# Attention mix with the turned probabilities as weights, and a column of ones among the values

## What was changed

The mix takes the turned probabilities of one head, one chunk as weights (96 keys by 32 queries, every fourth column of `prob_t`), and that head's eight value columns and a column of ones as nine moving columns. The chunk picks the strip of 32 columns of the array, and so the 32 output rows. Nine columns of the result hold a head's mix and its sum, with tokens as rows, so that VectorE divides and adds straight from PSUM. The reduction of the probabilities, its spreading and small matmuls, ScalarE's copy of the mix and the four transposes of it are gone. A block's mix goes from 16 matmuls to 64. The values are stored with a ninth column of ones per head, in the padded DRAM copy too; GpSimd sets the ones at the start. `prob` has one buffer in place of two, the mix of a block comes two blocks later in TensorE's list, VectorE copies g = 0 and 3, ScalarE g = 1 and 2 at the block's end, and the side work shares one PSUM bank in place of two.

```diff
-        vpad = [nc.dram_tensor(f"v_padded{b}", (S + 2 * W, D), f32).ap() for b in range(B)]
+        vpad = [nc.dram_tensor(f"v_padded{b}", (S + 2 * W, HEADS * VD), f32).ap() for b in range(B)]
...
-        vsb = sb("vsb", [P, TILES, D])
-        vwin = sb("vwin", [KEYS, 3, CHUNKS // 2, D])
+        vsb = sb("vsb", [P, TILES, HEADS, VD])
+        pad_row = sb("pad_row", [W, HEADS, VD])
+        vwin = sb("vwin", [KEYS, 3, CHUNKS // 2, HEADS * VD])
...
-        prob = sb("prob", [P, 2, HG, CPB, KEYS])
+        prob = sb("prob", [P, HG, CPB, KEYS])
         prob_t = sb("prob_t", [KEYS, 2, HG, CPB * P])
-        sums = sb("sums", [P, 2, HG, CPB])
-        sums_h = sb("sums_h", [P, HG, CPB, HG])
-        omix = sb("omix", [P, CPB * P])
         rsum = sb("rsum", [P, HEADS])
-        att = sb("att", [P, D])
...
-        S_BANK, TURN_BANK, O_BANK, PICK_BANK = 0, 4, 6, 7
-        SUM_COL = D * HG - HEADS
-
-        SIDE_RUN, SIDE_ATTN = (6, 7), (PICK_BANK, O_BANK)
-        ON_PICK, ON_O = (PICK_BANK,) * 2, (O_BANK,) * 2
+        S_BANK, TURN_BANK, SIDE_BANK, O_BANK = 0, 4, 6, 7
+
+        SIDE_RUN, SIDE_ATTN = (SIDE_BANK, O_BANK), (SIDE_BANK, SIDE_BANK)
...
+            sp.wait_ge(pad_set, 3)
             for b in range(B):
                 for at in (0, S + W):
-                    sp.dma_start(vpad[b][at:at + W, :], zero[0:W, :]).then_inc(v_padded, 16)
+                    sp.dma_start(vpad[b][at:at + W, :], pad_row[:, :, :].rearrange("p h n -> p (h n)")).then_inc(v_padded, 16)
...
+            pool.memset(pad_row[:, :, 0:HD], 0.0).then_inc(pad_set, 1)
+            pool.memset(pad_row[:, :, HD:VD], 1.0).then_inc(pad_set, 1)
+            pool.memset(vsb[:, :, :, HD:VD], 1.0).then_inc(pad_set, 1)
...
                 u = blk * HG + g
                 s.wait_ge(mx_ready, u + 1)
-                if blk >= 2:
-                    s.wait_ge(prob_turned, u - 2 * HG + 1)
-                    s.wait_ge(sum_ready, blk - 1)
+                if blk:
+                    s.wait_ge(prob_turned, u - HG + 1)
                 for c in range(CPB):
-                    last = s.activation(prob[:, blk % 2, g, c, :], ps[:, S_BANK + g, c * KEYS:(c + 1) * KEYS], ACT.Exp,
+                    last = s.activation(prob[:, g, c, :], ps[:, S_BANK + g, c * KEYS:(c + 1) * KEYS], ACT.Exp,
                                         bias=nmx[:, g, c:c + 1])
                 last.then_inc(prob_ready, 1)
...
-            def copy_mix(blk):
-
-                s.wait_ge(o_ready, blk + 1)
-                if blk:
-                    s.wait_ge(mix_turned, blk)
-                s.activation(omix[:, :], ps[:, O_BANK, :], ACT.Copy).then_inc(omix_ready, 1)
-
-            def side_copies(blk):
+            def first_side(blk):
 
                 if blk == 5:
                     copy_half(A_B1, 1, 0, SIDE_ATTN)
+                if blk in (7, 8):
+                    queries(1, blk - 7, SIDE_ATTN)
+                if blk == 9:
+                    copy_half(R1B0, 0, 0, SIDE_ATTN)
+
+            def second_side(blk):
+
+                if blk == 5:
                     copy_half(A_B1, 1, 1, SIDE_ATTN)
                 if blk in (7, 8):
-                    queries(1, blk - 7, ON_PICK)
-                    keys(1, blk - 7, ON_O)
-                if blk == 9:
-                    copy_half(R1B0, 0, 0, ON_PICK)
+                    keys(1, blk - 7, SIDE_ATTN)
+                if blk == 10:
+                    copy_half(R1B0, 0, 1, SIDE_ATTN)
 
             def attn_block(blk):
 
-                if blk >= 1:
-                    copy_prob(blk - 1, 1)
-                    copy_prob(blk - 1, 2)
-                if blk >= 2:
-                    copy_mix(blk - 2)
-                if blk == 11:
-                    copy_half(R1B0, 0, 1, ON_PICK)
-                if blk < BLOCKS:
-                    exp(blk, 0)
-                if blk >= 1:
-                    copy_prob(blk - 1, 3)
-                side_copies(blk)
-                if blk < BLOCKS:
-                    for g in range(1, HG):
-                        exp(blk, g)
+                for g in range(HG - 1):
+                    exp(blk, g)
+                first_side(blk)
+                exp(blk, HG - 1)
+                copy_prob(blk, 1)
+                copy_prob(blk, 2)
+                second_side(blk)
...
+                if blk and g == 0:
+                    pe.wait_ge(turned_by_act, 2 * blk)
+                if blk and g == 1:
+                    pe.wait_ge(turned_by_dve, 2 * blk)
+                if g == 2:
+                    pe.wait_ge(turned_by_dve, 2 * blk + 1)
+                if g == 3:
+                    pe.wait_ge(turned_by_act, 2 * blk + 1)
                 for c in range(CPB):
-                    last = pe.transpose(ps[0:KEYS, TURN_BANK + u % 2, c * P:(c + 1) * P], prob[:, blk % 2, g, c, :], ident)
+                    last = pe.transpose(ps[0:KEYS, TURN_BANK + u % 2, c * P:(c + 1) * P], prob[:, g, c, :], ident)
                 last.then_inc(prob_turned, 1)
 
             def mix(blk):
 
                 b, t = blk // TILES, blk % TILES
-                pe.wait_ge(turned_by_dve, blk + 1)
-                pe.wait_ge(turned_by_act, 3 * (blk + 1))
+                pe.wait_ge(turned_by_dve, 2 * (blk + 1))
+                pe.wait_ge(turned_by_act, 2 * (blk + 1))
                 if blk:
-                    pe.wait_ge(omix_ready, blk)
+                    pe.wait_ge(x2_ready, blk)
                 else:
                     pe.wait_ge(q_taken, 2)
                 if t % HALF == 0:
                     pe.wait_ge(vwin_in[t // HALF], 16 * 3 * (b + 1))
-                for c in range(CPB):
-                    for g in range(HG):
-                        last = pe.matmul(ps[g * W:(g + 1) * W, O_BANK, c * P:(c + 1) * P],
-                                         vwin[:, (2 * b + t // HALF) % 3, t % HALF * CPB + c, g * W:(g + 1) * W],
-                                         prob_t[:, blk % 2, g, c * P:(c + 1) * P], start=True, stop=True)
+                for g in range(HG):
+                    for h in range(HG):
+                        col = (g * HG + h) * VD
+                        for c in range(CPB):
+                            probs = prob_t[:, blk % 2, g, c * P:(c + 1) * P].rearrange("k (q h) -> k h q", h=HG)
+                            last = pe.matmul(ps[c * W:(c + 1) * W, O_BANK, col:col + VD], probs[:, h, :],
+                                             vwin[:, (2 * b + t // HALF) % 3, t % HALF * CPB + c, col:col + VD],
+                                             start=True, stop=True)
                 last.then_inc(o_ready, 1)
 
-            def block_sums(blk):
-
-                pe.wait_ge(sums_h_ready, blk + 1)
-                if blk:
-                    pe.wait_ge(att_ready, blk)
-                for c in range(CPB):
-                    last = pe.matmul(ps[c * W:(c + 1) * W, PICK_BANK, SUM_COL:SUM_COL + HEADS], sel, sums_h[:, :, c, :],
-                                     start=True, stop=True)
-                last.then_inc(sums_turned, 1)
-
-            def turn_mix(blk):
-
-                pe.wait_ge(omix_ready, blk + 1)
-                if blk:
-                    pe.wait_ge(att_ready, blk)
-                heads = omix[:, :].rearrange("p (q h) -> p h q", h=HG)
-                for h in range(HG):
-                    at = h * (D - HD)
-                    last = pe.transpose(ps[:, PICK_BANK, at:at + D], heads[:, h, :], ident)
-                last.then_inc(mix_turned, 1)
-
...
+            def first_side(blk):
 
                 if blk == 5:
...
                     turn_half(A_B1, 1, 0, SIDE_ATTN)
...
+                if blk == 6:
+                    pe.wait_ge(half_copied, 2 * A_B1 + 2)
+                    value_proj(A_B1, 1, 0, SIDE_ATTN)
+                if blk == 7:
+                    pe.wait_ge(v_ready, 4)
+                    query_proj(1, 0, SIDE_ATTN)
+                if blk == 8:
+                    pe.wait_ge(k_ready, 3)
+                    query_proj(1, 1, SIDE_ATTN)
+                if blk == 9:
+                    pe.wait_ge(k_ready, 4)
+                    turn_half(R1B0, 0, 0, SIDE_ATTN)
+                if blk == 11:
+                    pe.wait_ge(half_copied, 2 * R1B0 + 2)
+                    logits(R1B0, 0, SIDE_ATTN)
+                if blk == 12:
+                    pe.wait_ge(logits_taken, 3)
+                    ranks(2, SIDE_ATTN)
+
+            def second_side(blk):
+
+                if blk == 5:
+                    pe.wait_ge(half_copied, 2 * A_B1 + 1)
                     turn_half(A_B1, 1, 1, SIDE_ATTN)
                 if blk == 6:
...
+                    pe.wait_ge(v_ready, 3)
                     value_proj(A_B1, 1, 1, SIDE_ATTN)
                 if blk in (7, 8):
...
                     pe.wait_ge(q_taken, blk - 4)
...
+                    key_proj(1, blk - 7, SIDE_ATTN)
+                if blk == 10:
                     pe.wait_ge(half_copied, 2 * R1B0 + 1)
...
+                    turn_half(R1B0, 0, 1, SIDE_ATTN)
...
```

(145 more changed lines are left out.)

## The computation

```python
x = x + 0.5 * _L0_ffn_ref(_layernorm(x, axis=-1), ...)
x = x + _L0_attn_ref(_layernorm(x, axis=-1), ...)
x = x + 0.5 * _L0_ffn_ref(_layernorm(x, axis=-1), ...)
# inside _L0_attn_ref, with h, w = 16, 32 and d = 8
scores = jnp.einsum('bcxhd,bcyhde->bcxhey', cq, ck3).reshape(b, s, h, 3 * w)
...
probs = jax.nn.softmax(scores.astype(jnp.float32), axis=-1).astype(hidden_states.dtype)
cp = probs.reshape(b, nc, w, h, 3, w)
cv3 = _chunk3(v.reshape(b, nc, w, h, d))
attn = jnp.einsum('bcwhpd,bcdhep->bcwhe', cp, cv3).reshape(b, s, h, d)
```

## Where the time went without the edit

| | before |
|---|---|
| time, median of 3 runs | 418.72 us (418.36 to 420.22) |
| the profiled execution's own time | 419.17 us |
| its span in the profile | 417.4 us |
| TensorE busy (matmuls; weight loads) | 367.9 us, 88%; 339.3 us, 81% |
| VectorE busy | 292.6 us, 70% |
| ScalarE busy | 237.0 us, 57% |
| GpSimd busy | 180.7 us, 43% |
| mean granted TensorE clock | 0.951 of full speed |

### Its profile

One profiled execution on the slowest core, in us unless ns is written; L12 is line 12 of the kernel. 1 busy time (PEld: TensorE's weight loads), 2 busy tenths in 40 slices (PEclk: granted clock), 3 DMA queues, 4 the chain that ended last, 5 costly groups with the idle time before them and its releaser, 6 DMA issues.

```text
span 417.4 us, 12060 instructions
## 1 busy us (share of the span) xinstructions
PE 367.9 (88%) x3820; PEld 339.3 (81%) x3820; DVE 292.6 (70%) x810; ACT 237.0 (57%) x562; POOL 180.7 (43%) x196
## 2 busy tenths in 40 slices
PE   7889999999989976958867796768999969999997
PEld 6889999999979864746646575657989969999996
DVE  4976865665885436887886789797587626875565
ACT  1233466666655557757757785784555636665332
POOL 2557176003762487532193201781006706700472
PEclk9699999999999989779996998899999989999999
DMA  8981124232432461100170000111023323422232
GB/s 236 380 333 52 52 89 120 80 82 72 116 83 77 116 132 53 51 2 2 53 152 2 2 2 9 52 54 38 27 69 110 91 75 90 138 75 57 70 78 76
DMA packets 42723, 35.95 MB, mean 86 GB/s; under 512 B 4784, under 2 KB 38960, under 8 KB 42416
## 3 DMA queue, kind: packets, MB, share of 16 engines
q1 hardware_dynamic: 37040, 22.23, 17.7%
q0 software_dynamic: 5344, 12.59, 11.4%
q10 hardware_dynamic: 288, 0.44, 0.4%
HBM read 19.84 MB, written 15.40 MB: 84 GB/s over the span
## 4 chain that ended last, share of the span: by engine, by line
PE 61%; DVE 18%; issue 7%; POOL 4%; ACT 4%; DMA 4%; ACTq 0%; DVEq 0%; POOLq 0%
PE ps L674 23%; PE ps L658 23%; DVE sums L1129 4%; PE ps L723 4%; POOL expert_rows L331 3%; ACT prob L480 2%; PE ps L641 2%; DVE nmx L1125 2%; PE ps L593 2%; PE ps L704 2%; PE ps L739 1%; PE ps L762 1%; DVE act L1075 1%; DVE x L1160 1%; DMA x<-x_in 1%
## 5 line engine op out<-in xcount | busy, mean ns | idle before, releaser
L674 PE MATMUL ps<-w,act 128*128 (+1 forms) x992 | 134.4, 279 | 2.3 <-DVE act L1075 1.6
L453 ACT ACTIVATE th<-ps 128x512 f32<-128x512 f32 x124 | 74.0, 597 | 98.1 <-PE ps L658 94.4
L674 PEld LDWEIGHTS ps<-w,act 128*128 128x128 f32 x992 | 122.0, 194 | 4.7 <-DVE act L1075 2.2
L1075 DVE SCALAR_TENSOR_TENSOR act<-th,ps 128x512 f32<-128x512 f32 x124 | 85.1, 686 | 41.4 <-ACT th L453 40.8
L658 PE MATMUL ps<-xt,w1u 128*128 128x128 f32 x736 | 98.9, 278 | 2.9 <-issue 2.7
L343 POOL DMA_INDIRECT got<-expert_out,slot_i x64 | 61.1, 954 | 82.7 <-DMA expert_out<-yall 64.4
L331 POOL DMA_INDIRECT expert_rows<-xn,slot_i x64 | 61.9, 967 | 75.9 <-DVE slot_i L1032 57.7
L658 PEld LDWEIGHTS ps<-xt,w1u 128*128 128x128 f32 x736 | 90.4, 193 | 5.2 <-issue 5.2
L480 ACT ACTIVATE prob<-ps,nmx 128x96 f32<-128x96 f32 x256 | 62.3, 371 | 32.8 <-DVE nmx L1125 32.8
L445 ACT ACTIVATE w1u<-w 128x512 f32 x92 | 58.0, 631 | 22.8 <-issue 18.8
L723 PE MATMUL ps<-cst,prob 128*96 128x128 f32 x256 | 45.3, 315 | 21.7 <-ACT prob L480 20.2
(11 more groups left out here) (90 smaller groups left out, 354.6 us busy)
## 6 DMA issues: line engine op xcount, KB each, us to landing
xrow<-expert_rows SPq DMA_DIRECT2D x92, 64.0 KB
expert_out<-yall SPq DMA_DIRECT2D x20, 256.0 KB
vwin<-v_padded POOLq DMA_DIRECT2D x12, 256.0 KB, 7.0
expert_rows<-zero SPq DMA_DIRECT2D x2, 1472.0 KB, 12.6
w<-w1t SPq DMA_DIRECT2D x1, 2048.0 KB, 12.9
w<-w2t SPq DMA_DIRECT2D x1, 2048.0 KB, 14.6
expert_rows<-xn,slot_i POOLq DMA_INDIRECT x64
got<-expert_out,slot_i POOLq DMA_INDIRECT x64, 2.5
```

The lines of the kernel that those rows point to most:

```text
L453: s.activation(th[:, k, :], ps[:, H_BANK + k, :], ACT.Tanh, scale=0.5).then_inc(th_ready, 1)
L674: last = pe.matmul(ps[:, Y_BANK + i % 2, 0:D], act[:, i % 2, c * P:(c + 1) * P], w, start=(c == 0), stop=(c == KCH - 1))
L1075: v.scalar_tensor_tensor(act[:, k, :], th[:, k, :], 1.0, ps[:, H_BANK + k, :], ALU.add, ALU.mult).then_inc(act_ready, 1)
```

## A guess before measuring

No engine was taken as full; a loop of waits including VectorE's sums set the attention step. Of 20 us on the chain 13 are kept, five earlier blocks add 2: 418.7 less 15, so 404 us, 394 to 417.

## Measured

Run time went up by 1.2%.

The changed kernel takes 425.95 us (median of 4 runs, 421.03 to 428.58) against 418.54 us before (median of 4): a ratio of 1.0121, 95% interval 1.0063 to 1.0179, so 0.6 to 1.8% slower, or some 5 us; that is less than the 2% from which a time counts as slower here. The ratio is worked out from fast runs alone, without the slow one of 428.58 us, and so is not the quotient of the two medians. The forecast was 404 us, faster.

What follows compares the result with a forecast made beforehand.

Steps and rivals of the forecast that it cites:

- the price of the mix: Attention blocks, TensorE: 128 records a block in place of 32 would cost between 1.2 and 4.8 us; 2 us taken, partly hidden.
- 13 of the 20 us that it saw on the chain: Stretch of ten block steps: about two thirds of the 20 us on the chain of waits would be kept, 13 us.
- The ten steps from the scores of block 5 to those of block 15: Scores at 188.90 to 273.20 us: 8.43 us a block would fall to near 6 us, perhaps 7.2 with side work.
- The gain of the sums: VectorE's sums in the attention blocks: 12.2% of the chain over 114 us, 13.9 us, removed by the change.
- The first five blocks: The five earlier attention blocks, held by the combining of the first layer, would add 2 us of gain.
- the turns of the mix: Attention blocks: turns of the mix take 5.4% of the chain, 6.2 us, removed by the change.
- The rival of the prediction: TensorE's mix: strips don't load side by side, 29 ns a record, mix 3.7 us, kernel about 434 us; slower given 0.11.

## Afterwards

### Why the prediction was wrong

**The main cause of the slowdown is the stream of small matmuls on TensorE.** With the mix done by 16 matmuls in each of the 16 attention blocks in place of 64, all else as changed, the kernel takes 0.9688 of the time before instead of 1.0121: 18 us. About half of that stands in the changed kernel's trace as gaps: TensorE stood still 9.4 us at eight places inside mixes, with no engine or transfer of data as the releaser, against 0.4 us with the 16-matmul mix.

**The gaps are the supply of instructions.** A mix of 64 f32 matmuls is 256 instructions (128 matmul records and 128 weight loads) and runs in 2.11 us. TensorE's list in the trace holds 11,400 instructions (10,328 records and 1,072 of its sequencer), 2,653 more than before, and the instruction queue brings 44 packets of 16,384 bytes, ten more than before: about 260 instructions a packet, so a mix uses up one packet. The Trainium skill ("Runtime: NRT & Kernel Launch", section "Instruction fetch mechanics") says that instructions are refilled in blocks of 256 by a DMA queue while the current ones run, and that crossing a boundary is mostly hidden. The first agrees with the packets here; the second does not hold for this mix, with gaps of 0.4 to 4.5 us. Counted through the changed kernel's trace in the order of their starts, all eight gaps come at instruction 193 or 194 of a block of 256, and each ends 2.2 to 2.7 us after a packet of that queue has started. The same holds, with 2.2 to 2.9 us, for all 27 gaps inside mixes in the four other kernels that keep the stream (one mix quartered, neighbouring weight columns, two buffers of probabilities, values moved forward).

The largest gap, 4.5 us, lies in block 8, while the transfer of batch 1's value windows fills the DMA engines (over 100% by the records in 212 to 215 us). Its packet came late: when the other packets of 155 to 285 us started, TensorE was 11 to 161 instructions into its block of 256, and when this one started it had come to the end. With that one mix quartered and the fifteen others left, 5.5 us came back (3 to 8), about four times the 1.4 us of matmuls taken out, and from the scores of block 8 to those of block 9 it took 8.7 us in place of 13.5. That the fetch waited behind those transfers is read from these times; no run took the transfers away.

**The step that failed is the price of the mix.** The prediction took 2 us a block, partly hidden behind the exponentials, and kept 13 of the 20 us that it saw on the chain, so it left some 7 us for the mix and all small losses. The stream cost 18 us. The ten steps from the scores of block 5 to those of block 15, forecast at about 7.2 us in place of 8.43, took 8.82 us. The mix's own time was right (2.11 us), and at its best so was the hiding: the shortest block took 5.88 us, against 5.75 with the quartered mixes. What the sum put at nothing is the supply: 256 instructions in 2 us ran out, 9.4 us in all. What it overlooked as well is how little slack TensorE then has. Before, TensorE waited 20.2 us for the exponentials; after, 4.1 us, so that a stop which that wait could have absorbed can now lengthen the block. How the other half of the 18 us parts into running time and clock is not shown. The granted clock alone does not part the two kernels: with all mixes quartered its mean was 0.919 of full speed, in the changed kernel 0.924, and blocks 9 to 15 took 41.2 us at 0.81 against 45.1 us at 0.85. Around the largest gap (212 to 218.5 us) it was 0.53, so nearly all the time at 1.2 GHz; it fell at 212.4 us, before that gap began (214.08 us) and after TensorE had waited 1.7 us for GpSimd.

**The gain of the sums was priced rightly.** The forecast took the VectorE sums off the path for 13.9 us by the chain's shares. With only the sums left out of the kernel before, it ran 13 us faster (10 to 16; ratio 0.9689). The first five blocks of the changed kernel took 34.0 us in place of 41.3, a gain of 7.3 us where the forecast gave 2. The further 6.2 us that the forecast saw in the turns of the mix did not appear: with the 16-matmul mix the whole change is worth the same 3.1% as the sums alone, though the intervals of these two runs leave room for some 4 us, and part may have been given back as follows.

**What else gave time back is read only from traces.** From the scores of block 15 to the second layer's first matmuls it takes 15.9 us after and 11.8 before, as two mixes now follow each other there with the block's last additions between (13.9 with the quartered mixes). Blocks 6 to 8 take 21.4 us against 15.6, where the second value projection waits 2.7 us for the one side bank and the store, windows and query spread follow it (19.2 with the quartered mixes). Moving those values forward brought 1.8 us in that stretch and some 3 us in all, not clear of the noise. A second buffer of probabilities brought nothing measurable.

**The rival of the prediction was not what happened.** It said that strips of the array might not load side by side, 29 ns a record, 3.7 us a mix and 434 us. A record took 16.5 ns with strided and 9.8 ns with neighbouring columns. That it named a slowdown was luck: the time went to a cause that was not on the list.

### What to carry to other kernels

Count instructions as well as columns. When a change turns few long matmuls into many short ones, compare the time in which they run with the rate at which the instruction queue's packets have been landing, and look at what other transfers are under way there; a gap marked "issue" inside a run of equal instructions is the sign, above all when the gaps come at the same place of every block of 256 instructions. And when a long wait on the critical engine is filled with work, count the stops that the wait used to absorb.

### What the runs showed of the hardware

- TensorE's instruction supply can be the limit: eight gaps of 0.4 to 4.5 us in streams of 256 instructions per 2.1 us, all at one place of a block of 256 instructions, and each ending 2.2 to 2.7 us after an instruction packet had started. When the same stream ran in 1.26 us the gaps came to 12.8 us, against 8.5 to 11.2 in three executions with the slower mixes.
- A weight load of 32 f32 columns, every fourth one (16 bytes apart), with nine moving columns, takes 16.5 ns a record over four column strips; with neighbouring columns 9.8 ns, both at full clock. At half of full speed the mixes of 128 such records took 2.24 and 2.14 us in place of 2.11 and 1.26, so there the stride cost next to nothing. The Trainium skill ("SBUF — State Buffer", section "Door 1: The DMA port swizzle") says that reads within one 16-byte line run at full bandwidth, that each read which crosses to a new line pays a penalty, and that one can stride for free as far as four f32. The penalty agrees with this case, where each column lay in a line of its own; a stride of four f32 was not free.
